# Earlier loads and splits at the seams of four stages, and a closing stage with two accumulators and 16 router matmuls

## The edit

Query stage: Wq comes in pieces of 128 output columns, each loaded and split between two tiles of x, and a product waits only for its own piece. Key stage: the first weights and context are split chunk by chunk with the products following; the mask tile, the row of ones and the first two steps' loads of attention are done in this stage. Attention: Wo goes through two raw buffers, its eight pieces spread over heads 1 and 3 of the first four steps. Closing: the first loads come ahead of the small ones, the product has two accumulators, the high part of h meets both halves of the router weights in one matmul of 64 columns (two matmuls per chunk, 16 per tile), and the two halves are added by the reduction that takes the logits out of PSUM. The exponentials and the weights are computed for all tiles at once in the ranking stage. The raw and split buffers change places in SBUF accordingly.

```diff
...
+        w_high = t.sb("w_hi", [P, KC, DM], F32R)
+        w_low = t.sb("w_lo", [P, KC, DM - 2 * P], F32R)
+        w = [[w_high[:, :, m * P:(m + 1) * P] for m in range(KC)],
+             [w_low[:, :, m * P:(m + 1) * P] for m in range(KC - 2)] + later.w_lo]
+        w_raw = t.sb("w_raw", [P, 2, KC, P], F32)
...
+        W_LOADS = [(n,) for n in range(ST + 2)] + [(KC - 2, KC - 1), ()]
...
-                sp.dma_start(bq[:, :], bq_col).then_inc(s_bq, 16)
-                for n in range(2):
-                    sp.dma_start(x_in[:, n, :], xv[n]).then_inc(x_loaded[n], 16)
-                for c in range(KC):
-                    after(sp, w_lo, c - 1)
-                    sp.dma_start(w_raw[:, c % 2, :], wv[c]).then_inc(w_in[c % 2], 16)
-                with sp.Fori(1, TT // 2) as j:
+                for n in range(ST + 4):
+                    after(sp, xn_ready, n - 1)
+                    sp.dma_start(x_in[:, n % 2, :], xv[n]).then_inc(x_loaded[n % 2], 16)
+                    if n == 0:
+                        sp.dma_start(bq[:, :], bq_col).then_inc(s_bq, 16)
+                    for m in W_LOADS[n]:
+                        after(sp, w_lo, m - 1)
+                        sp.dma_start(w_raw[:, m % 2, :, :], wv[m]).then_inc(w_in[m % 2], 16)
+                with sp.Fori((ST + 4) // 2, TT // 2) as j:
...
+                def high_of_weights(m):
+                    act.wait_ge(w_in[m % 2], 16 * (m // 2 + 1))
+                    nc.scalar.copy(w[0][m], w_raw[:, m % 2, :, :]).then_inc(w_hi, 1)
                 root(0)
-                for c in range(KC):
-                    act.wait_ge(w_in[c % 2], 16 * (c // 2 + 1))
-                    nc.scalar.copy(w[0][:, c, :], w_raw[:, c % 2, :]).then_inc(w_hi, 1)
                 for n in range(1, ST + 1):
                     root(n)
+                    high_of_weights(n - 1)
...
+                        if isinstance(i, int) and i == 0 and k < 2:
+                            for m in (ST + 2 * k, ST + 2 * k + 1):
+                                high_of_weights(m)
...
-                pe.wait_ge(w_lo, KC)
...
+                                pe.wait_ge(w_lo, m + 1)
...
+class AttentionLoads:
+    D3, ROWS, RING = 3 * HD, 3 * HD + 1, 4
+    def __init__(self, nc, ctx, q_parts, k_parts, v_rows, mask_rows):
+        t = Tools(nc, ctx, "first")
+        self.qs_full = [t.sb(f"qs{s}", [P, HPG, SEQ], F32R) for s in range(2)]
+        self.qs = [q[0:self.ROWS, :, :] for q in self.qs_full]
+        self.q_out = self.qs_full[0][:, :, :].rearrange("p (s h) t -> p s h t", s=2)
+        self.w_lo = [self.qs_full[1][:, 2 * s:2 * s + 2, :].rearrange("p a (b f) -> p (a b) f", f=P) for s in range(2)]
+        self.ks = [t.sb(f"ks{s}", [self.ROWS, SEQ], F32R) for s in range(2)]
+        self.vs = [t.sb(f"vs{s}", [P, ST, HD], F32) for s in range(self.RING)]
...
+    def queries_and_keys(self, sp, i, batch, slot):
+        for c, part in enumerate((0, 1, 0)):
+            sp.dma_start(self.ks[slot][c * HD:(c + 1) * HD, :].bitcast(F32), self.kv[i, part])\
+                .then_inc(self.qk_in[slot], 16)
+        for c, part in enumerate((0, 0, 1)):
+            sp.dma_start(self.qs[slot][c * HD:(c + 1) * HD, :, :].bitcast(F32), self.qv[i, part])\
+                .then_inc(self.qk_in[slot], 16)
+        sp.dma_start(self.ks[slot][self.D3:self.ROWS, :].bitcast(F32), self.mask_rows[bass.ds(batch, 1), :])\
+            .then_inc(self.qk_in[slot], 16)
+    def values(self, sp, i, slot):
+        sp.dma_start(self.vs[slot][:, :, :], self.vv[i]).then_inc(self.v_in[slot], 16)
...
+                sp.wait_ge(mask_stored, 16)
+                sp.wait_ge(k_stored[0], 16)
+                for s in range(2):
+                    sp.wait_ge(v_stored[s], 16 * ST // 2)
+                for i in range(2):
+                    first.queries_and_keys(sp, i, 0, i)
+                    first.values(sp, i, i)
...
-                nc.scalar.copy(wk[0][:, :, :], w_raw[:, 0, :, :]).then_inc(w_hi, 1)
-                nc.scalar.copy(wv[0][:, :, :], w_raw[:, 1, :, :]).then_inc(w_hi, 1)
+                act.wait_ge(c_loaded[0], 16)
+                for c in range(KC):
+                    nc.scalar.copy(wk[0][:, c, :], w_raw[:, 0, c, :]).then_inc(first_hi, 1)
+                    nc.scalar.copy(ct[0][0][:, c, :], c_in[0][:, c, :]).then_inc(first_hi, 1)
+                nc.scalar.copy(wv[0][:, :, :], w_raw[:, 1, :, :]).then_inc(wv_hi, 1)
...
+                        dve.wait_ge(s_mask, 16)
+                        nc.vector.tensor_scalar(first.ms[:, :, :], ms_raw[:, :, :], MASKED, None, ALU.mult)\
+                            .then_inc(s_ones, 1)
...
+                for c in range(KC):
+                    pe.wait_ge(first_lo, 2 * c + 2)
+                    for m in range(MK):
+                        done = keys_chunk(m, 0, c)
+                        if c == KC - 1:
+                            done.then_inc(k_ready, 1)
+                pe.wait_ge(wv_lo, 1)
...
+        def chunk(i, r):
+            return 2 * i + r // 2 if isinstance(i, int) and i < KC // 2 and r % 2 == 1 else None
...
+                def load_weights(c):
+                    sp.dma_start(w_raw[:, c % 2, :], wo_t[c * P:(c + 1) * P, :]).then_inc(w_in[c % 2], 16)
+                for c in range(2):
+                    load_weights(c)
...
+                    for r in range(HPG):
+                        c = chunk(i, r)
+                        if c is not None and c + 2 < KC:
+                            sp.wait_ge(w_lo, c + 1)
+                            load_weights(c + 2)
...
-                        act.wait_ge(w_in, 16 * (c + 1))
-                        nc.scalar.copy(w[0][:, c, :], w_raw[:, :]).then_inc(w_hi, 1)
+                        c = chunk(i, r)
+                        if c is not None:
+                            act.wait_ge(w_in[c % 2], 16 * (c // 2) + 16)
+                            nc.scalar.copy(w[0][:, c, :], w_raw[:, c % 2, :]).then_inc(w_hi, 1)
...
-                for s in range(2):
-                    nc.vector.memset(qs[s][D3:ROWS, :, :].bitcast(F32), 1.0).then_inc(s_ones, 1)
-                dve.wait_ge(s_mask, 16)
-                nc.vector.tensor_scalar(ms[:, :, :], ms_raw.rearrange("p (k t) -> p k t", k=2 * ST)[:, 0:ST, :],
-                                        MASKED, None, ALU.mult).then_inc(s_addend, 1)
-                dve.wait_ge(s_addend, 1)
...
-        rt = [t.sb("rt_hi", [P, KC, NEXP], F32R), t.sb("rt_lo", [P, KC, NEXP], F32R)]
+        rt = t.sb("rt", [P, KC, 2, NEXP], F32R)
...
-        acc = t.ps("acc", [P, DM])
-        lg = t.ps("lg", [P, NEXP])
+        acc = [t.ps(f"acc{s}", [P, DM]) for s in range(2)]
+        lg = t.ps("lg", [P, 2, NEXP])
...
-                def exponentials(i):
-                    act.wait_ge(lg_step, i * 4 + 4)
-                    nc.scalar.activation(ex[:, :], top[:, 0:TOPK], ACT.Exp, bias=small[:, 4:5],
-                                         accum_out=small[:, 5:6]).then_inc(s_ex, 1)
...
-                    nc.vector.scalar_tensor_tensor(x1[:, :], acc[:, :], kept.gate[:, 0:1], xb[:, :], ALU.mult,
+                    nc.vector.scalar_tensor_tensor(x1[:, :], acc[slot][:, :], kept.gate[:, 0:1], xb[:, :], ALU.mult,
...
-                    nc.vector.tensor_copy(logits[:, :], lg[:, :]).then_inc(lg_step, 1)
-                    dve.wait_ge(lg_step, i * 4 + 1)
+                    nc.vector.tensor_reduce(logits[:, :], lg[:, :, :].rearrange("p h e -> p e h"), AX.X, ALU.add)\
+                        .then_inc(lg_step, 1)
+                    dve.wait_ge(lg_step, i * 3 + 1)
                     carry(dve, ticks)
                     nc.vector.max(top[:, :], logits[:, :]).then_inc(lg_step, 1)
-                    dve.wait_ge(lg_step, i * 4 + 2)
+                    dve.wait_ge(lg_step, i * 3 + 2)
                     carry(dve, ticks)
                     nc.vector.max_index(top_i[:, :], top[:, :], logits[:, :]).then_inc(lg_step, 1)
-                    nc.vector.tensor_scalar(small[:, 4:5], top[:, 0:1], -1.0, None, ALU.mult).then_inc(lg_step, 1)
-                    dve.wait_ge(lg_step, i * 4 + 3)
+                    nc.vector.tensor_copy(kept.top[:, i, :], top[:, 0:TOPK])
+                    dve.wait_ge(lg_step, i * 3 + 3)
                     nc.vector.tensor_copy(kept.expert[:, i, :], top_i[:, 0:TOPK])
-                    dve.wait_ge(s_ex, i + 1)
-                    nc.vector.reciprocal(small[:, 5:6], small[:, 5:6]).then_inc(w_step, 1)
-                    dve.wait_ge(w_step, i * 2 + 1)
-                    nc.vector.tensor_scalar(kept.weights[:, i, :], ex[:, :], small[:, 5:6], kept.gate[:, 1:2],
-                                            ALU.mult, ALU.mult).then_inc(w_step, 1)
-                    dve.wait_ge(w_step, i * 2 + 2)
...
                     pe.wait_ge(ht_lo, i + 1)
-                    after(pe, lg_step, i * 4)
+                    after(pe, lg_step, i * 3)
                     for c in range(KC):
```

(127 more changed lines are left out.)

103 lines of the change are left out of this document (40 added, 63 removed).

## The program it belongs to

```python
x = x + tanh(g_xattn) * xattn(layernorm(x), ctx)      # 32 query heads, 8 key/value heads, head width 32, two masks
x = x + tanh(g_ffn) * ffn(layernorm(x))
# xattn: q = X @ Wq.T + bq; k, v = ctx @ Wk.T + bk, ctx @ Wv.T + bv
#        softmax(masked(q k / sqrt(32))) v @ Wo.T + bo
# ffn:   h = rmsnorm(x) * norm_w; scores = softmax(h @ router_w.T)   # 32 experts
#        topk_w, topk_ids = top_k(scores, 4); topk_w = topk_w / sum(topk_w)
#        x + sum_k topk_w * (silu(h w1_gate) * (h w1_up)) @ w2 + shared(h)
```

## Where the time went without the edit

| what | value |
|---|---|
| time, median of 3 runs | 6032.38 us (6028.18 to 6032.74) |
| the profiled execution, its own time | 6028.75 us |
| its span | 6027.2 us |
| PE busy | 5803.6 us (96%) |
| DVE, ACT, POOL busy | 50%, 38%, 25% |
| granted clock, mean of the span | 0.978 |
| longest PE wait at the head of the closing stage, c_acc for c_ot_lo | 15.4 us |
| PE wait in its last tiles, c_lg for c_small | 10.7 us |
| PE wait for the sums of the ranking | 33.1 us |

### Its profile

The page is one execution under the profiler, slowest core; times in us unless marked ns, Lnnn a source line. Parts: engine busy times, 40 slices in busy tenths (PEclk is TensorE's granted clock), DMA queues, the critical chain, the costliest instruction groups (busy, mean ns, idle before and its releaser), DMA issues.

```text
span 6027.2 us, 96060 instructions
## 1 busy us (share of the span) xinstructions
PE 5803.6 (96%) x30232; PEld 4676.2 (78%) x30234; DVE 3010.2 (50%) x5221; ACT 2287.0 (38%) x4264; POOL 1500.9 (25%) x1944
## 2 busy tenths in 40 slices
PE   7989799999989987999999999999999999999998
PEld 6879566666668875888888888888888888888887
DVE  4433599999967764222333343333333333334555
ACT  2222599999944431111323232323322233221110
POOL 0012466666633323222000000000000000002332
PEclk9999899999999988999999999999999999999999
DMA  3334333333333323542444443444434344335565
GB/s 136 136 146 143 95 77 83 85 82 85 82 114 127 135 112 113 188 157 91 147 143 143 143 158 127 146 139 146 139 118 139 132 139 146 111 132 190 200 215 191
DMA packets 312556, 803.68 MB, mean 133 GB/s; under 512 B 68688, under 2 KB 104184, under 8 KB 311648
## 3 DMA queue, kind: packets, MB, share of 16 engines
q1 hardware_dynamic: 188864, 385.56, 20.7%
q0 software_dynamic: 65808, 223.14, 11.3%
q10 hardware_dynamic: 57744, 193.49, 8.3%
HBM read 595.83 MB, written 231.39 MB: 137 GB/s over the span
## 4 chain that ended last, share of the span: by engine, by line
PE 61%; DVE 0%; ACT 0%; issue 0%; POOL 0%; DVEq 0%; POOLq 0%
PE e_gu L115 13%; PE e_gu L113 13%; PE e_gu L114 13%; PE e_y_ps L115 6%; PE e_y_ps L113 6%; PE e_y_ps L114 6%; PE e_xt_ps L1511 3%; PE e_at_ps L1549 2%; DVE e_y_out L1473 0%; DVE e_y_out L1464 0%; DVE e_xt_lo L128 0%; DVE e_at_lo L128 0%; DVE e_act L1483 0%; ACT e_act L1411 0%; ACT e_xt_hi L1380 0%
## 5 line engine op out<-in xcount | busy, mean ns | idle before, releaser
L1483 DVE TENSOR_TENSOR e_act<-e_act,e_gu 128x512 f32<-128x512 f32 x209 | 143.5, 686 | 1384.6 <-ACT e_act L1411 1384.6
L552 POOL TENSOR_SCALAR a_sm<-a_sm,a_rsum 128x512 f32<-128x512 f32 x1024 | 691.2, 694 | 330.3 <-DVE a_rsum L635 330.2
L1411 ACT ACTIVATE e_act<-e_gu 128x512 f32<-128x512 f32 x209 | 124.7, 597 | 1645.8 <-PE e_gu L115 1645.8
L573 ACT ACTIVATE a_sm<-a_sm,a_least 128x512 f32<-128x512 f32 x1024 | 736.4, 741 | 21.3 <-issue 16.7
L629 DVE CUSTOM_DVE_ANT_0 a_sm<-a_s,a_ms 128x512 f32<-128x512 f32 x1024 | 685.0, 691 | 25.6 <-PE a_s L678 18.8
L113 PE MATMUL e_y_ps<-e_w_hi,e_at_hi 128*128 128x512 f32 x1672 | 669.6, 400 | 7.3 <-DVE e_at_lo L128 7.3
L113 PE MATMUL e_gu<-e_w_hi,e_xt_hi 128*128 128x512 f32 x1712 | 675.8, 395 | 0.0
L115 PE MATMUL e_gu<-e_w_lo,e_xt_hi 128*128 128x512 f32 x1712 | 667.7, 390 | 0.0
L114 PE MATMUL e_gu<-e_w_hi,e_xt_lo 128*128 128x512 f32 x1712 | 667.0, 390 | 0.0
L115 PE MATMUL e_y_ps<-e_w_lo,e_at_hi 128*128 128x512 f32 x1672 | 653.8, 391 | 0.0
L114 PE MATMUL e_y_ps<-e_w_hi,e_at_lo 128*128 128x512 f32 x1672 | 652.6, 390 | 0.0
(11 more groups left out here) (211 smaller groups left out, 10622.6 us busy)
## 6 DMA issues: line engine op xcount, KB each, us to landing
opening_raw<-in_w SPq DMA_DIRECT2D x408, 512.0 KB, 4.3
y_rows<-e_y_out ACTq DMA_DIRECT2D x145, 512.0 KB, 2.6
a_qs<-q_parts SPq DMA_DIRECT2D x192, 256.0 KB
q_parts<-q_q_out POOLq DMA_DIRECT2D x64, 512.0 KB, 2.9
opening_x<-h_rows POOLq DMA_DIRECT2D x64, 512.0 KB, 5.1
e_base<-base_rows ACTq DMA_DIRECT2D x64, 512.0 KB, 6.7
y_rows<-h_rows SPq DMA_DIRECT2D x48, 512.0 KB, 4.6
q_x_in<-in_x SPq DMA_DIRECT2D x32, 512.0 KB, 3.5
```

The costliest lines, as they stand in the source:

```text
L552: nc.gpsimd.tensor_scalar(sm[r][:, n, :], sm[r][:, n, :], rsum[:, r, n:n + 1], 1.0, ALU.mult, ALU.mult).then_inc(p_norm, 1)
L573: nc.scalar.activation(sm[r][:, n, :], sm[r][:, n, :], ACT.Exp, bias=least[:, r, n:n + 1], scale=-1.0, accum_out=total[:, r, n:n + 1]).the ...
L1411: nc.scalar.activation(act_sb[:, :], gu[:, 0, :], ACT.Silu).then_inc(silu_ready, 1)
L1483: nc.vector.tensor_tensor(act_sb[:, :], act_sb[:, :], gu[:, 1, :], ALU.mult).then_inc(act_ready, 1)
```

## Timing with the edit

The kernel now needs 2.3% less time.

The changed kernel takes 5892.37 us (median of 4 runs, 5889.04 to 5896.81) against 6032.56 us before: the ratio is 0.9769, 95% interval 0.9752 to 0.9786, so 140 us or 2.3% faster. The profiled execution took 5889.11 us with a span of 5887.6 us. TensorE is busy 5733.9 us (97%), and the mean granted clock is 0.988 of 2.4 GHz where it was 0.978.

What follows compares the result with a forecast made beforehand. TensorE was taken to bound the kernel except at stage starts. Seams 45 us, closing tiles 60 and the closing stage's head and last tiles 12, less 2 in the ranking, made 115 us saved: 5917 us, between 5880 and 5965.

Steps and rivals of the forecast that it cites:

- The closing tile comes to 14 us: Closing stage: both TensorE's and VectorE's paths come to 14 us a tile, from 15.9, so 32 tiles save 60 us.
- the longer of its two paths: Closing tile: TensorE's path, 15.9 us less 1.2 and 0.3, beside VectorE's path; the prediction put both at 14 us.
- VectorE binds the closing tile as much as TensorE does: Closing tile: VectorE waits 3.4 us for the product, 1.6 a tile for exponentials, which leave with 0.4 of small operations.
- The second accumulator is worth 0.3 us a tile: Closing stage: a second accumulator for the product saves TensorE 0.3 us a tile.
- Eight router matmuls fewer save 1.2 us a tile: Closing stage: eight fewer small router matmuls, at 0.15 us each, save TensorE 1.2 us a tile.
- The pieces of Wo cost attention 18 us: Attention: a_pv's four waits, 18.6 us, nearly all go with two buffers and spreading; with a little clock, 18 us saved.
- The kernel's start, with Wq split between the tiles of x, gives 8 us: Kernel's head: of 36.1 us of waits only 8 come back; VectorE still normalises four tiles and splits four pieces first.
- The key stage: Start of the key stage: of 22.6 us of waits about 11, whole-tensor splits, are saved by going chunk by chunk.
- the head of attention: Start of attention: of 14.8 us of waits 8 are saved, since the loads are issued ahead.
- The gathered exponentials cost the ranking 2 us: Ranking stage: the exponentials gathered there give back 2 us of the saving.
- The head and the tail of the closing stage: Closing stage: its head and last tiles give perhaps 12 us more, before the ranking's 2 us are returned.
- The way to the other side: Closing tiles stay on VectorE's chain, stores and loads end seams last, pieces interrupt ScalarE, clock drops: about 6048 us; slower 0.02.

## Review

### Why the prediction was right, and where its steps were off

The change gained 140 us, 2.3%; 115 had been forecast, and the measured 5892 us lies inside the range. The main cause is the 32 closing tiles: from the first closing product to the last the time fell from 499.8 to 435.1 us, 15.6 to 13.6 a tile, 65 of the 140 us. What carries them was shown by undoing one part at a time: with 24 router matmuls again the changed kernel took 48 us more, with the exponentials in each tile again 34 us more, with one accumulator again nothing (5891.7 against 5892.4 us). The two parts help each other: with only the exponentials moved out the closing products took 483.1 us, 17 less than before, with only the router shortened 467.7, 32 less, and with both 65 less. The second cause is attention's opening, 32 us, and the rest comes from the other places where a stage starts or ends, 43.9 us, which were read from the traces and not undone one by one.

**The closing tile comes to 14 us: near the measured 13.6, but in part by luck.** The prediction's own terms for TensorE were 15.9 less 1.2 for the router and 0.3 for the accumulator. That is 14.4, the longer of its two paths, and would have saved 48 us and not 60. Measured, the router gave 0.9 us a tile and the accumulator nothing. What made up for it was not in the sum: TensorE's pauses and the return of its clock, together over 1 us a tile. In the tiles of the kernel before TensorE was busy 292.65 of 300 us at a clock of 0.93; in the changed kernel it is busy throughout at 1.00.

```profile
1800.00:2100.00 300.00, 292.65 (x1507) 249.87 (x1506) 217.28 (x395) 135.19 (x198) 101.12 (x38) 0.93 0.35 129
```

So of the 65 us some 28 are the eight matmuls, about 12 the pauses, and the 25 left go with the clock. The last two are an estimate from this line, since pauses and low clock can fall together.

**VectorE binds the closing tile as much as TensorE does: right.** The prediction had seen that VectorE hardly waited for the product and stood 1.6 us a tile for the exponentials. Undoing shows both limits. With the exponentials back in each tile TensorE waited for VectorE's h (16.9 us in 15 tiles) and VectorE practically never for the product; with 24 router matmuls it was the reverse, TensorE without a pause in 200 us and VectorE waiting for its product in 11 of 13 tiles. One tile of VectorE in the kernel before (start, length in us, the instruction, and in brackets the idle time before it) shows it:

```profile
1964.71 0.17 DVE L963 CAST kept_expert<-c_top_i 128x4 uint32 x1
1966.60 0.16 DVE L965 RECIPROCAL c_small<-c_small 128x1 f32<-128x1 f32 x1 [1.71 <-ACT c_ex L860]
1966.89 0.29 DVE L967 TENSOR_SCALAR kept_weights<-c_ex,c_small,kept_gate 128x4 f32 x1
1967.40 1.28 DVE L918 SCALAR_TENSOR_TENSOR c_x<-c_acc,kept_gate,c_xb 128x1024 f32<-128x1024 f32 x1 [0.23 <-DVE kept_weights L967]
```

and the same place after the change:

```profile
1960.89 0.17 DVE L1015 CAST kept_expert<-c_top_i 128x4 uint32 x1
1961.50 1.28 DVE L969 SCALAR_TENSOR_TENSOR c_x<-c_acc,kept_gate,c_xb 128x1024 f32<-128x1024 f32 x1 [0.44 <-PE c_acc L115]
```

From kept_expert to the addition it was 2.69 us and is 0.61, and the addition now waits for TensorE. Three quarters of the wait was a table load of ScalarE, which loads a table at least twice in a tile because square roots and exponentials take turns. ScalarE in that tile before:

```profile
1964.88 1.28 ACT L860 ACT_TABLE_LOAD   x1 [3.89 <-issue]
1966.17 0.30 ACT L860 ACTIVATE c_ex<-c_top,c_small 128x4 f32<-128x4 f32 x1
```

The Trainium skill, "ScalarE: Activation LUTs", section "Table sets: the hidden batching unit", says that exp and sqrt lie in different table sets, so that going from one to the other costs a load each time; section "What ACT_TABLE_LOAD costs" has about 1283 ns for one, and the trace agrees (1.28 us for the load itself; the exponential starts right behind it). Gathering all exponentials in one instruction of the ranking stage removes these loads: one table load is left in 400 us of the closing stage.

**The second accumulator is worth 0.3 us a tile: wrong.** TensorE's waits for the addition in the kernel before were real (12.3 us in 14 tiles), but they came from VectorE being late. Once the addition starts when the product ends, its 1.28 us pass while TensorE is in the transposes and the router. With one accumulator and everything else changed there was no wait in 200 us of steady tiles, and 1.7 us in the whole stage. Two accumulators do not help against the lateness either: with the exponentials back in each tile and both accumulators kept, TensorE waited for h instead. The kernel before with two accumulators and nothing else changed was not run. The Trainium skill, "TensorE: Matmul & The Clock Gate", section "HAM oscillation — how this bites in real kernels", tells of another kernel in which PSUM double-buffering gave no further gain once a reordered loop kept the engine busy, and this case agrees (5891.7 us with one accumulator, 5892.4 with two).

**Eight router matmuls fewer save 1.2 us a tile: the price was too high, the worth too low.** The prediction took 0.15 us for each small matmul, from what was left of a tile of 15.9 us beside the product, at a clock of 0.93. In the trace they start 0.11 us apart at full clock, so eight are 0.9 us a tile, 28 us in all. A matmul of 64 columns keeps the same distance as one of 32 (PE in the changed kernel, start and length in us):

```profile
1961.80 0.28 PE L1062 MATMUL c_lg<-c_rt,c_ht_hi 128*128 128x64 f32 x1
1961.91 0.26 PE L1064 MATMUL c_lg<-c_rt,c_ht_lo 128*128 128x32 f32 x1
1962.02 0.28 PE L1062 MATMUL c_lg<-c_rt,c_ht_hi 128*128 128x64 f32 x1
```

The other 20 of the 48 us that putting back 24 router matmuls cost go with the clock: 0.95 instead of 1.00 in the same 200 us, with TensorE busy all the time. The prediction had priced everything at the clock of before and had no term for its return. Why a busy TensorE is granted less behind about every second such group is not explained here. What the runs show is that either part put back, the 24 matmuls or the exponentials in each tile, is enough to bring a loss of clock back (0.95 with each), and that the changed kernel has neither.

**The pieces of Wo cost attention 18 us: mis-sized, 32.** Wo, the weight of the closing product, is split in eight pieces during the first steps of attention. Only TensorE's waits had been counted. ScalarE stood 6 us at the end of each of four steps, waiting for the second piece's load, since the single buffer was free only after GpSimd had made the low part. The kernel before, waits between 600 and 760 us and a window of steady attention:

```profile
ACT wo_hi L611 <- DMA a_w_raw<-in_wo_t: 24.2, 4, 6.2
```

```profile
880.00:1080.00 200.00, 198.57 (x1412) 131.03 (x1409) 196.01 (x502) 194.39 (x466) 136.34 (x203) 1.00 0.35 85
```

TensorE, VectorE and ScalarE are all busy 97% or more in attention, so nothing can make up for a stop of ScalarE; that the engines need time to fill up again behind each stop is a reading and was not measured apart. With the old handling put back into the changed kernel attention took 1059.4 us, to 0.1 us the time of before; with the second buffer and the early loads, but both pieces at the end of a step, 1038.3; with the spreading over heads as well 1027.5. So 21 us are the buffer with its early loads and 11 the spreading.

**The kernel's start, with Wq split between the tiles of x, gives 8 us: mis-sized, 17.** The prediction had VectorE right as what paces the first tiles, four norms and four pieces, but took that work for larger than it is. In the changed kernel a tile with its piece takes VectorE 5.3 us, two low parts of 1.23 us among them, and the first product starts at 30.7 us instead of 47.8. The key stage (11 forecast, 9.6 measured) and the head of attention (8 and 8.5) came out as said.

**The gathered exponentials cost the ranking 2 us: about right.** The wait for GpSimd's identity at the start of the experts grew from 18.6 to 20.4 us, and was 18.6 again with the exponentials back in each tile. The head and the tail of the closing stage, with that included, gave 8.7 us where 10 had been forecast. The way to the other side, in which the early stores and loads would still end each stage's start last, did not come about: with the closing and ranking stages of before, the other changes alone gave 65 us. Nor did the closing tiles stay on VectorE's chain: it now waits for TensorE.

### What to carry to other kernels

When two engines are nearly level in a loop, shortening both can buy more than the two parts taken alone (65 us against 17 and 32 here); test each part by undoing it, since the wait that a trace names (here for the accumulator) may be only the other engine's lateness. Look on a full engine for short operations that wait on another engine's table load or on a single staging buffer, and move them out of the loop or load them ahead: their price was here the full engines' whole stop (32 us) and not the matmul engine's wait (18.6). Price a change at the clock that it will leave, and not only at the clock of before. Put small matmuls with the same stationary operand together: 64 columns cost here what 32 did.

### What the runs showed of the hardware

- The granted clock fell to half behind about every second group of 8 transposes and 24 matmuls of 32 columns although TensorE was never idle (0.55 in the 3.8 us behind one, 11 falls in some 24 tiles), and stayed at 1.00 in steady tiles with 16 matmuls in the group. The Trainium skill, "TensorE: Matmul & The Clock Gate", section "HAM oscillation — how this bites in real kernels", warns of idle gaps; this loss came without one.
- Router matmuls of 32 and of 64 columns both start 0.11 us apart at full clock, where a 512-column one takes 0.23 us.
- The low part of o (c_ot_lo) took VectorE 1.22 us, or up to 3.5, for the same shape. In the closing stage of the kernel before 11 of 32 took longer than 1.3 us. Each of these started together with GpSimd's sum c_xb or while it ran, and ended 1.08 us after it. Where VectorE started first it took its 1.22 us, and GpSimd's sum took 3.3 us instead of 2.4. So the two did not run side by side. Both cases in the kernel before:

```profile
1825.26 2.36 POOL L826 TENSOR_TENSOR c_xb<-c_x_in,c_bo_wide 128x1024 f32<-128x1024 f32 x1 [6.99 <-DVE c_x L918]
1826.35 2.35 DVE L128 TENSOR_TENSOR c_ot_lo<-c_o_in,c_ot_hi 128x1024 fp32r<-128x1024 f32 x1 [1.16 <-ACT c_ot_hi L850]
...
1842.09 1.22 DVE L128 TENSOR_TENSOR c_ot_lo<-c_o_in,c_ot_hi 128x1024 fp32r<-128x1024 f32 x1
1842.25 3.29 POOL L826 TENSOR_TENSOR c_xb<-c_x_in,c_bo_wide 128x1024 f32<-128x1024 f32 x1 [6.13 <-DVE c_x L918]
```

  In the changed kernel only 2 of 32 were long, and the mean fell from 1827 to 1317 ns in the stretches compared. What that was worth in kernel time was not tested apart.
